# Causal attention on Trainium2: clearing the future's weights on GpSimd after the exp instead of masking scores on TensorE, and query scores ahead of key scores

## The diff under test

In the causal layer the key masks of units 0 to 6 are left out; GpSimd sets the weights of the future keys in E to zero once the exp has ended, and the outputs wait for that. Unit 7 keeps its mask. The first maxima of the causal layer are taken for query tile 1 first, and those of tile 0 lie in bank O. In both layers the scores by query of unit 2 now come ahead of the scores by key of unit 0, and in the wide layer the context's projections stand behind unit 0 instead of unit 1. The wait for the maxima stands ahead of the subtraction too, and only there for unit 0 of the causal layer. The counts of matmuls that only keep TensorE busy change: 4 for 2 behind the norm of the mixture of experts, 1 for 3 at the causal layer's stack, and 2 new ones at each wait for xT and at the causal wait for z.

```diff
-AWAKE_MOE, AWAKE_NORM, AWAKE_STACK, AWAKE_END = 6, 2, 3, {"d": 6, "e": 10}
+AWAKE_MOE, AWAKE_NORM, AWAKE_TURN, AWAKE_STACK, AWAKE_END = 6, 4, 2, 1, {"d": 6, "e": 10}
...
+    first_units = (0, 1) if wide else (1, 0)
...
+    def first_bank(u):
+
+        return O[:, 0, :] if causal and u == 0 else Sc[:, u, :]
...
+        if causal:
+            for n in range(UNITS - 1):
+
+                pool.wait_ge(exp_done, n + 1)
+                block = E[:, n % 4, :, S - P * len(queries(n)):S - P * len(queries(n)) + P]
+                pool.affine_select(block, block, [[0, GJ], [1, P]], ALU.is_ge, 0.0, 0, -1).then_inc(past_done, 1)
...
-        for u in range(2):
+        for u in first_units:
             maximum(u)
...
         mm.then_inc(x_turned, 1)
+        keep_awake(pe, AWAKE_TURN, Sc[:, 1, 512:1024])
         pe.wait_ge(xT_done, 1)
...
-            pe.wait_ge(max_done, TT * g + TT)
+            if wide or n:
+                pe.wait_ge(max_done, TT * g + TT)
...
-            if causal:
+            if causal and n == UNITS - 1:
 
                 for half in range(2):
                     dst = pair(n)[:, 512 * half:512 * half + 2 * nq].rearrange("p (n q) -> p n q", n=2)
                     pe.matmul(dst[:, :, 0:P], identb[:, :], held["causal_k"][:, kt], start=False, stop=False,
                               skip_group_check=True)
+            pe.wait_ge(max_done, TT * g + TT)
...
+            if causal and n < UNITS - 1:
+                pe.wait_ge(past_done, n + 1)
             pe.wait_ge(exp_done, n + 1)
...
         else:
+            keep_awake(pe, AWAKE_TURN, Sc[:, 1, 512:1024])
             pe.wait_ge(z_done, NZ)
-            first_maxima(0)
-            first_maxima(1)
+            for u in first_units:
+                first_maxima(u)
...
         for n in range(UNITS):
-            if n == 0:
-                by_key(0)
-                by_query(2)
-            else:
-                if n + 2 < UNITS:
-                    by_query(n + 2)
-                by_key(n)
-            if n == 1 and wide:
+            if n + 2 < UNITS:
+                by_query(n + 2)
+            by_key(n)
+            if n == 0 and wide:
                 pe.wait_ge(v_done, NV)
                 context.project_k(pe, A[:, 0, :])
```

More of the change, by code:

```diff
@@ L1829, in attention @@
         rden, hn, hT = sc.sb("rden", [P, TT, H]), sc.sb("hn", [P, TT, D]), sc.sb("hT", [P, S])
+        past_done = sc.sem("past_done")
     xres = sc.sb("xres", [P, TT, D])
@@ L1989, in maximum @@
             keys = n_keys(qt)
-            dve.wait_ge(max_full, u + 1)
-            src = Sc[:, min(u, 1), :].rearrange("p (f x) -> p f x", f=2)[:, :, 0:2 * keys]
+            dve.wait_ge(max_full, (first_units.index(u) if u < TT else u) + 1)
+            bank = first_bank(u) if u < TT else Sc[:, 1, :]
+            src = bank.rearrange("p (f x) -> p f x", f=2)[:, :, 0:2 * keys]
             dst = mx[:, qt, :].rearrange("p (f h) -> p f h", f=2)[:, :, 2 * g:2 * g + 2]
@@ L2106, in by_query, with at_half @@
             mm.then_inc(max_full, 1)
+        def at_half(u, half):
+            return half * first_bank(u).shape[-1] // 2
         def first_maxima(u):
@@ L2112, in first_maxima @@
                 pe.wait_ge(masked_done, (2 if wide else 1) * (half + 1))
-                mm = pe.matmul(Sc[:, u, 512 * half:512 * half + 2 * keys], z[:, 0, u * P:(u + 1) * P],
-                               masked[:, half, :, 0:keys], start=True, stop=not causal, skip_group_check=True)
+                at = at_half(u, half)
+                mm = pe.matmul(first_bank(u)[:, at:at + 2 * keys], z[:, 0, u * P:(u + 1) * P],
+                               masked[:, half, :, 0:keys], start=at % 512 == 0, stop=not causal, skip_group_check=True)
             if causal:
                 for half in range(2):
-                    dst = Sc[:, u, 512 * half:512 * half + 2 * keys].rearrange("p (c k) -> p c k", c=2)
+                    at = at_half(u, half)
+                    dst = first_bank(u)[:, at:at + 2 * keys].rearrange("p (c k) -> p c k", c=2)
                     mm = pe.matmul(dst[:, :, keys - P:keys], identb[:, :], held["causal_q"][:, u],
```

## The computation

```python
def _L1_attn_ref(representations, Wc, bc, Wo, bo):      # "wide", tag d: 16 heads, q/k 8 wide, v 64 wide
    cp = leaky_relu(einsum('btd,cd->btc', representations, Wc) + bc)
    q, k, v = ...
    attn = softmax(einsum('bqhd,bkhd->bhqk', q, k) / SCALE, axis=-1)
    out = einsum('bhqk,bkhd->bqhd', attn, v).reshape(B, T, V_DIM)
    return representations + leaky_relu(einsum('btv,dv->btd', out, Wo) + bo)

def _L1_xattn_ref(query, key_value, Wq, bq, Wk, bk, Wv, bv, Wo, bo):   # "causal", tag e: 16 heads of 8
    scores = einsum('bqhd,bkhd->bhqk', Q, K) / sqrt(HEAD_DIM)          # K, V from the context
    scores = where(tril(ones((256, 256), bool)), scores, -inf)
    attn = softmax(scores, axis=-1)
    out = einsum('bhqk,bkhd->bhqd', attn, V)
    return out.transpose(0, 2, 1, 3).reshape(B, SQ, D_MODEL) @ Wo.T + bo
```

## Where the time went without the edit

| | |
|---|---|
| time, median of 3 | 452.25 us (450.84 to 452.58) |
| the profiled execution | 453.76 us, span of its slowest core 451.9 us (cores 444.5 to 451.9) |
| PE busy | 390.9 us (86%) |
| DVE busy | 345.0 us (76%) |
| ACT busy | 237.7 us (53%) |
| POOL busy | 187.1 us (41%) |
| scores by key, exp: ACT L1956, x16 | 14.7 us |

### Profiler output for the unedited kernel

How to read it: one execution, slowest core, us unless ns; L and a number is a source line. 1 busy time by engine, 2 the same in 40 slices (tenths; PEclk the granted TensorE clock), 3 DMA queues, 4 the chain that set the end, 5 groups by cost and what they waited for, 6 DMA issues and landing times. The chain is left out here.

```text
span 451.9 us, 10038 instructions; the slowest of 8 cores (444.5 to 451.9 us)
## 1 busy us (share of the span) xinstructions
PE 390.9 (86%) x3514; PEld 239.0 (53%) x3514; DVE 345.0 (76%) x1010; ACT 237.7 (53%) x481; POOL 187.1 (41%) x271
## 2 busy tenths in 40 slices
PE   3773775789999989999999889999998988998884
PEld 1441543333545445444344578888886754664443
DVE  5565764889898999998884359999999867756453
ACT  2258672658877786667667624444444404532341
POOL 4425644473244523031202149999999620401001
PEclk9856885969999999999999999999999989999998
DMA  6976638844362312220300054112211102101000
GB/s 152 216 157 141 161 89 127 167 104 109 95 141 67 99 26 60 62 80 9 95 3 25 1 147 121 48 50 55 60 52 47 37 12 71 36 1 35 1 1 12
DMA packets 46481, 33.60 MB, mean 74 GB/s; under 512 B 6840, under 2 KB 42570, under 8 KB 46304
## 3 DMA queue, kind: packets, MB, share of 16 engines
q1 hardware_dynamic: 44064, 31.95, 29.5%
q10 hardware_dynamic: 2368, 1.02, 1.0%
HBM read 21.08 MB, written 0.26 MB: 47 GB/s over the span
## 5 line engine op out<-in xcount | busy, mean ns | idle before, releaser
L1302 DVE CUSTOM_DVE_ANT_0 m_masked<-tail_banks,m_maskq 128x256 bf16<-128x256 f32 x192 | 68.7, 420 | 5.2 <-PE tail_banks L1453 4.6
L1174 ACT ACTIVATE m_E<-tail_banks 128x1024 f32<-128x1024 f32 x64 | 62.1, 1021 | 16.5 <-PE tail_banks L1487 16.2
L587 PE MATMUL tail_banks<-held_c_phi,xT 128*128 128x128 f32 x512 | 62.7, 275 | 0.4 <-PEq L884 0.4
L587 PEld LDWEIGHTS tail_banks<-held_c_phi,xT 128*128 128x128 f32 x512 | 61.1, 192 | 3.1 <-issue 0.6
L365 ACT ACTIVATE c_E<-tail_banks 128x1024 f32<-128x1024 f32 x32 | 32.7, 1023 | 48.8 <-PE tail_banks L473 46.8
L1118 ACT ACTIVATE m_W<-m_W,m_bs 128x128 f32<-128x128 f32 (+1 forms) x128 | 46.3, 444 | 9.0 <-POOL m_W L1024 4.7
L327 POOL TENSOR_TENSOR c_half_sum<-c_E 128x512 f32<-128x512 f32 x32 | 40.6, 1268 | 5.5 <-ACT c_E L365 3.1
L404 DVE TENSOR_REDUCE c_M<-tail_banks 128x128 bf16<-128x1024 f32 x32 | 37.6, 1174 | 2.7 <-PE tail_banks L587 2.6
L1487 PE MATMUL tail_banks<-m_maskk,held_identb 128*128 128x512 bf16 x128 | 38.8, 384 | 0.0
L1500 PE MATMUL tail_banks<-m_E,m_bV 128*32 128x256 f32 x512 | 33.2, 384 | 0.4 <-DVE m_mx L1302 0.3
L383 DVE RECIPROCAL c_Rz<-c_Zs 128x128 f32<-128x128 f32 x32 | 30.1, 940 | 1.2 <-POOL c_Zs L329 1.2
(11 more groups left out here) (314 smaller groups left out, 793.8 us busy)
## 6 DMA issues: line engine op xcount, KB each, us to landing
m_W<-gates_g_dram SPq DMA_DIRECT2D x28, 256.0 KB, 6.2
c_We<-in_c_W SPq DMA_DIRECT2D x16, 256.0 KB, 2.7
m_bq<-m_bparts SPq DMA_DIRECT2D x48, 64.0 KB
m_bk<-m_bparts SPq DMA_DIRECT2D x48, 64.0 KB
m_aq<-m_aparts SPq DMA_DIRECT2D x48, 32.0 KB, 2.9
m_ak<-m_aparts SPq DMA_DIRECT2D x42, 32.0 KB, 2.4
xT<-in_xT SPq DMA_DIRECT2D x4, 256.0 KB, 6.4
x_all<-in_x SPq DMA_DIRECT2D x1, 1024.0 KB, 12.1
```

The lines of the kernel that those rows point to most:

```text
L587: return pe.matmul(self.L[u % 3][:, b * P:(b + 1) * P], xT[:, b, tt * P:(tt + 1) * P], phi[:, c * P:(c + 1) * P], start=b % 4 == 0, stop=T ...
L1174: act.activation(E[:, (2 * g + kt) % 4, :, :], Sc[:, i, :].rearrange("p (j q) -> p j q", j=GJ), ACT.Exp, scale=SCALE).then_inc(pair_free[i ...
L1302: ins = dve.tensor_tensor_reduce(masked[:, at, c, :], src[:, c * S:(c + 1) * S], maskq[:, qt], 1.0, -3e38, ALU.add, ALU.max, mx[:, qt, col ...
```

## Forecast, written ahead of the run

TensorE was taken as the engine ending last in both attention layers, in the causal one alternating with ScalarE's exp and VectorE's maximum. Wide 1.3 + causal 2.0 = 3.3 us; 452.25 - 3.3 = 449.0 us, range 447.4 to 450.9.

## Measured

The edit saved 0.74% of the run time.

The changed kernel took 449.55 us (median of 10 runs, 446.90 to 452.39) against 452.74 us of the kernel before on the same chip. The ratio is 0.9926 with a 95% interval of 0.9899 to 0.9952, which is 2.2 to 4.6 us off 452.74. The profiled execution took 449.59 us; its slowest core spans 447.9 us, where before it was 451.9 us.

A forecast was written before the change was run, and what follows sets the result against it.

The forecast's parts named there:

- Wide layer: Wide attention layer: query scores first and the context's projections in TensorE's wait for maximum 2, worth 0.4 + 0.93 = 1.3 us.
- First causal maxima: Causal layer: query tile 1's maximum starts first and hides the other, but stacked queries land close behind; 0.2 us.
- Seven key masks off TensorE: Causal layer: key masks, 0.33 us in the chain, seven times, leave TensorE; 2.3 us gained.
- Waits for the selects: Causal layer: outputs of the wide exps wait some 0.25 us for GpSimd's select, four times; 1.0 us lost.
- Causal layer as a whole: Causal layer: following the order through unit by unit gives 2.0 us less at the last output.
- Awake matmuls: Extra matmuls (0.21 us each) fit into waits of 0.5 us; they may return or cost some tenths; counted 0.
- The strongest way to the other side: Causal layer: selects run far longer or hand over late, seven outputs wait about 1 us each; near 456 us; slower: 0.05.

## Afterwards

### Why the prediction was right in its total and wrong in two of its terms

The forecast was 449.0 us, 3.3 us less than before, and 449.55 us was measured, at a ratio of 0.9926 (0.9899 to 0.9952), which is 3.35 us of 452.74 us. **The main cause is a shorter path in the two attention layers. On cores whose clock did not fall, the two layers together went from 70.8 to 67.9 us, 2.8 us: 1.3 us of it is a wait of TensorE that the wide layer's new order fills, and 1.5 us is the causal layer, above all seven key masks off TensorE.** The clock adds to this in the profiled executions: averaged over all eight cores the two layers went from 72.22 to 67.93 us, since in the kernel before the granted clock had fallen on six cores in the wide layer and on one in the causal one.

- *Wide layer, 1.3 us: right.* The prediction put the context's projections (0.49 + 0.44 us) into TensorE's wait for a maximum and let the next query scores start 0.4 us sooner. With the order alone changed, the wide layer took 38.8 us instead of 40.2. In the changed kernel the projections run from 379.97 to 380.90 us, right behind the first subtraction of the maxima, and the next query scores start at 380.90 without a wait.
- *First causal maxima, 0.2 us: right in kind, too small.* The prediction had the larger tile's maximum hide the other's and took the stacked queries' DMA for the cap. Alone, the turn gave 0.4 us (30.6 to 30.2).
- *Seven key masks off TensorE, 2.3 us: mis-sized, and this step failed.* It multiplied 0.33 us, the length of a piece in the chain. Masks off, with no selects in their place, took the causal layer from 29.9 to 28.4 us, which is 1.5 us, or 0.21 us each. The chain's piece runs to the start of the next group, which then reads 0.11 us shorter than without a mask in front.
- *Waits for the selects, 1.0 us: right in kind, too large.* Leaving the selects out of the changed kernel gave back 0.7 us (29.1 to 28.4). Six of the seven selects took 0.64 us, as the prediction's row of 0.65 us had it. It was not four equal waits of 0.25 us: the first two wide exps cost some 0.13 us each, and 0.47 us came at the end, where the outputs wait 0.32 us for the last select, which has no key scores beside it, and 0.23 us for one that took 1.03 us because it started 0.15 us behind a VectorE instruction with two operands in SBUF.
- *Causal layer as a whole, 2.0 us: 0.5 too much.* It was 1.5 us. The prediction's own terms, 0.2 + 2.3 - 1.0, also give 1.5 us; to reach 2.0 us it counted 0.5 us more from the order of the units, with no row for it. It expected the second query scores over 1 us sooner, and with the order alone they did start 1.1 us sooner behind the norm, but the first exp started 0.3 us later, and the layer gained 0.2 us. The measured parts are 0.4 of first maxima, 0.2 of the order and 1.5 of masks, less 0.7 of selects, which makes 1.4. That the named terms give the measured 1.5 us is luck: the masks were 0.8 us too large, the waits for the selects 0.3 us too large and the first maxima 0.2 us too small.
- *Awake matmuls, 0: failed by the traces, open by the times.* The prediction read a granted clock below full at the head of the wide layer and counted nothing. In the kernel before, six of eight cores fell to half clock there and lost 1.5 to 1.7 us each. With the awake matmuls alone none did, and the kernel's time changed by a ratio of 0.9985 (0.9959 to 1.0011), 0.7 us at its middle and not clear of noise. In one profiled execution each, 16 of 32 cores fell over four kernels without the new matmuls, and 0 of 32 over four with them.

So the total owes something to luck too: 0.5 us too much in the causal layer stands against nothing for the clock, whose share of the time is not settled. The strongest way to the other side, selects that make each output wait 1 us, did not come: one select of seven ran long, and even the run where only the selects replaced the masks was faster, at a ratio of 0.9976 (0.9959 to 0.9994).

What stays open: how much of the measured 3.35 us is clock. Half of the cores fell without the matmuls, by chance, so the slowest core does not always lose its 1.6 us, and the interval of 2.2 to 4.6 us holds both 2.8 us and 4.3 us. Which of the added matmuls keeps the clock, those behind the norm or those at the wait for xT, was not tried.

### What to carry to other kernels

What an instruction group in the middle of a pipelined TensorE stream is worth is not the length of its piece in the chain. Compare the start of the group before and of the group behind, with and without it, or take columns over clock; here 0.33 us was worth 0.21. When work moves to another engine behind an exp, look at the unit that has nothing to hide it, here that of the last select, and at what the other engines read at that time: here the one of two overlapping instructions of GpSimd and VectorE that started second took 0.31 to 0.39 us longer. In a study on eight cores take a stage's length from every core's trace: cores that agree within 0.1 us settle what ten timed runs with an interval of over 1 us either way leave open.

### What the runs showed that was not expected

The fall of the clock is a matter of chance for each core, and costs some 1.6 us a time. In the kernel before TensorE had idled 0.96 us ahead of the wide layer's transposes and then, but for 0.41 us of transposes, until xT was copied (timeline before, core 7):

```profile
369.63 0.41 PE L2075 MATMUL tail_banks<-held_ident,x_all 128*128 128x128 f32 x2 [0.96 <-PEq L291]
370.58 1.22 PE L2079 MATMUL tail_banks<-d_xT,later_d_wk 128*128 128x256 f32 x2 [0.54 <-ACT d_xT L1911]
```

Core 0 of the same execution has the same two waits, kept its clock, and took 0.70 us for the matmuls of the second line. Four matmuls in place of two behind the norm, and two beside the copy, sufficed in 32 of 32 cores.

A third place fell in kernels with the new order: the end of the wide layer, on 3, 3 and 2 of 8 cores (in turn the kernel with the order alone, the changed kernel without masks and selects, and the one with the masks put back) and on 0 of 8 in the changed kernel's own profile, on none of 32 cores with the old order. The matmuls that only keep TensorE busy there show it, in the changed kernel without masks and selects (core 2), and the granted clock in the stretch that holds them:

```profile
399.66 2.74 PE L1870 MATMUL tail_banks<-held_identb 128*128 128x512 bf16 x6
```

```profile
398.50:402.40 3.90, 3.83 (x15) 2.13 (x16) 2.75 (x10) 0.02 (x1) 1.47 (x3) 0.64 0.00 0
```

and in the changed kernel (core 2):

```profile
406.93 1.47 PE L1870 MATMUL tail_banks<-held_identb 128*128 128x512 bf16 x6
```

The six ran to 402.40, while the norm's last step had started at 400.91, and held up the next layer's transposes, so that the wide layer takes 39.5 to 39.9 us on these cores (one of which had also fallen at the head, and took 41.5 us) instead of 38.8. On one core of the run with the order alone the granted clock then stayed at 0.50 for 10 us (402 to 412), and its causal layer took 33.6 us instead of 30.4. Work meant to keep the clock is itself on the path when the clock has fallen. Whether the new order makes this likelier, or 8 of 32 against 0 of 32 is something else, was not tried.
